# Grouped-query attention whose projections for the next chunk are woven between its own steps

### What is the reference?

```python
# L3 mixer: grouped-query attention, 32 query heads, 8 key/value heads, D = 32
def _L3_attn_ref(x, wq, bq, wk, bk, wv, bv):          # x = layernorm(h)
    xq = (x @ wq + bq).reshape(B, S, H, D)
    xk = (x @ wk + bk).reshape(B, S, KV, D)
    xv = (x @ wv + bv).reshape(B, S, KV, D)
    ...
    q = _rope(xq, cos, sin)
    k = _rope(xk, cos, sin)
    k = jnp.repeat(k, REP, axis=2)
    v = jnp.repeat(xv, REP, axis=2)
    scores = jnp.einsum('bqhd,bkhd->bhqk', q, k) / jnp.sqrt(jnp.float32(D))
    probs = jax.nn.softmax(scores.astype(jnp.float32), axis=-1)
    out = jnp.einsum('bhqk,bkhd->bqhd', probs, v).reshape(B, S, E)
    return out
...
    # L0: softmax attention with a causal mask, 32 heads;  L1: sigmoid attention, 4 heads
    out = jnp.einsum('bhts,bshd->bthd', attn, V)       # the product with the values
```

### What does the change do?

In L3 the projections, the rotary embedding and the layer norm of the next chunk are cut into small pieces (`fill`: a quarter of a projection tile, one rotary tile, and so on) and dealt out by a fixed table (`sched`) between the steps of the attention of the present chunk, on every engine. Queries, keys and values have two sets of buffers for it. The first chunk's projections stand alone before the loop, and the last chunk's attention alone after it. The projection tiles now share one PSUM bank, the transposes another, and rotary, layer norm and value turns a third. The rotary embedding changes: GpSimd multiplies by cosine and sine, TensorE adds the two in PSUM by two fp32 products (identity and rotation), ScalarE copies the high part and VectorE subtracts for the low part; before, it was one fp32 product on TensorE, one multiplication on GpSimd and four operations on VectorE.

In L0, L1 and L3 the products with the values read all 128 rows of both operands in place of 65; the rows behind are cleared once, ahead of each stage, by `clear_rest`.

```diff
+        pt_all = [words(pt_at + i * QT * S, QT * S) for i in range(2)]
+
+        def clear_rest(v, *bufs):
+
+            for x in bufs:
+                x = x[64:P] if len(x.shape) == 2 else x[64:P].rearrange("p a b -> p (a b)") if len(x.shape) == 3 \
+                    else x[64:P].rearrange("p a b c -> p (a b c)")
+                v.memset(x, 0.0).then_inc(V.done(f"clear{V.here}"), 1)
+
...
-                    mm = pe.matmul(out_of(u, j), v_of(u, j), pt_buf[u % 2][:, j * S:(j + 1) * S],
+                    mm = pe.matmul(out_of(u, j), v_of(u, j), pt_all[u % 2][:, j * S:(j + 1) * S],
...
-                                     lambda u, j, q=g - LAG: v_tok[q // 2 % 2][:, (q % 2 * 16 + 4 * u + j) * HD:
+                                     lambda u, j, q=g - LAG: v_all[q // 2 % 2][:, (q % 2 * 16 + 4 * u + j) * HD:
...
-                                mm = pe.matmul(PS[:, O_BANK[m % 5], b * S:(b + 1) * S], v3_tok[b][:, m * P:m * P + P],
-                                               att[:, b, m // 2, :], start=True, stop=True)
+                                mm = pe.matmul(PS[:, O_BANK[m % 5], b * S:(b + 1) * S], v3_all[b][:, m * P:m * P + P],
+                                               att_all[:, b, m // 2, :], start=True, stop=True)
...
+        qs7 = [parts(at, KT, CT) for at in (q0_at, q1_at)]
+        ks7 = [parts(at, 2, CT) for at in (k0_at, k1_at)]
+        s7 = [words(s3_at + i * GH * S, QT, QT, S, rows=S) for i in range(3)]
+        g_ps, r_ps = PS[:, 7, 0:CT], PS[:, 0, 0:CT]
+        pt_ps, o_ps = PS[0:S, 5, 0:QT * S], PS[:, 6, 0:QT * S]
+
+        fill = []
+        for m in range(NQ7):
+            fill += [("gemm", m, i) for i in range(4)]
+            if 1 <= m <= NR7:
+                fill.append(("rope", m - 1, 0))
+            if m == 3:
+                fill.append(("mean", 0, 0))
+            if m == 7:
+                fill.append(("var", 0, 0))
+        fill += [("turn", 0, 0), ("turn", 1, 0)]
+        cost = dict(gemm=0.68, rope=0.9, mean=0.45, var=0.45, turn=0.85)
+        gaps = []
+        for i in range(GROUPS + TAIL):
+            tail = i >= TAIL
+            gaps += [0.75 if i < GROUPS else 0.0] + ([0.45, 0.75, 0.75, 0.75, 0.3] if tail else [0.0] * 5)
+        whole = sum(gaps) + sum(cost[x] for x, _, _ in fill)
+        sched, at, now = [], 0, 0.0
+        for j, piece in enumerate(gaps):
+            now += piece
+            here = []
+            while at < len(fill) and (now < whole * (j + 1) / len(gaps) or j == len(gaps) - 1):
+                here.append(fill[at])
+                now += cost[fill[at][0]]
+                at += 1
+            sched.append(here)
+        assert at == len(fill)
...
+        def project_p(pe, d, p, what, m, i):
+
+            if what == "gemm":
+                w, f = (w_q, m) if m < KT else (w_k, m - KT) if m < NR7 else (w_v7, m - NR7)
+                if i == 0:
+                    if m == 0:
+                        pe.wait_ge(SX.sem, SX.prev("lo", d))
+                        round_before(pe, QA, f"ev{NQ7 - 1}", d)
+                    else:
+                        pe.wait_ge(QA.sem, QA.at(f"ev{m - 1}", d))
+                for k in (2 * i, 2 * i + 1):
+                    for w_part, x_part in ((0, 0), (0, 1), (1, 0)):
+                        mm = pe.matmul(g_ps, w[:, k, w_part, f * P:f * P + P], xs[p][:, x_part, k, :],
+                                       start=k == 0 and w_part + x_part == 0, stop=k == KT - 1 and w_part == 1)
+                if i == 3:
+                    mm.then_inc(QP.done(f"gemm{m}"), 1)
+            elif what == "rope":
+                r_free(pe, what, m, d)
+                pe.wait_ge(QG.sem, QG.at(f"sin{m}", d))
+                pe.matmul(r_ps, ident, tcos[m % 2], start=True, stop=False)
+                pe.matmul(r_ps, const("rotate"), tsin[m % 2], start=False, stop=True).then_inc(QP.done(f"rope{m}"), 1)
+            elif what == "turn":
...
+        def project_a(a, d, p, what, m, i):
+
+            if what == "gemm" and i == 3:
+                a.wait_ge(QP.sem, QP.at(f"gemm{m}", d))
...
+                    dst, b = raw[m % 2], bias("q_b", m) if m < KT else bias("k_b", m - KT)
...
+                    dst, b = vT7[:, m - NR7, :], bias("v_b", m - NR7)
+                a.activation(dst, g_ps, ACT.Identity, bias=b).then_inc(QA.done(f"ev{m}"), 1)
+            elif what == "rope":
+                a.wait_ge(QP.sem, QP.at(f"rope{m}", d))
+                dst = qs7[p][:, m] if m < KT else ks7[p][:, m - KT]
+                a.activation(dst[:, 0], r_ps, ACT.Copy).then_inc(QA.done(f"hi{m}"), 1)
...
+        def project_g(g, d, what, m, i):
+            if what == "gemm" and i == 3 and m < NR7:
+                g.wait_ge(QA.sem, QA.at(f"ev{m}", d))
...
+                for x, dst in (("cos", tcos), ("sin", tsin)):
+                    g.tensor_tensor(dst[m % 2].rearrange("p (b s) -> p b s", b=CB),
+                                    raw[m % 2].rearrange("p (b s) -> p b s", b=CB),
+                                    const(f"{x}_q" if m < KT else f"{x}_k").unsqueeze(1).broadcast_to([P, CB, S]), ALU.mult
+                                    ).then_inc(QG.done(f"{x}{m}"), 1)
...
+        def project_v(v, d, p, nxt, what, m, i):
+
+            if what == "rope":
+                v.wait_ge(QA.sem, QA.at(f"hi{m}", d))
+                dst = qs7[p][:, m] if m < KT else ks7[p][:, m - KT]
+                v.tensor_tensor(dst[:, 1], r_ps, dst[:, 0], ALU.subtract).then_inc(QV.done(f"lo{m}"), 1)
+            elif what == "mean":
+                ln_v2(v, d, nxt, r_ps)
+            elif what == "var":
+                ln_v4(v, d, r_ps)
+                ln_v5(v, d)
+                split_xn(v, d, d, 1 - p)
...
+                for what, m, i in fill:
+                    if (what, m, i) == ("gemm", KT, 0):
+                        pe.wait_ge(WV.sem, WV.at(f"lo{len(units) - 1}"))
+                    project_p(pe, 0, 0, what, m, i)
+
...
-                with pe.Fori(0, NC) as c:
...
-                    pe.wait_ge(SX.sem, SX.prev("lo", c))
-                    for m in range(NQ7 + 2):
...
-                        if m < NQ7:
...
-                            gemm3(pe, PS[:, 1 + m % 4, 0:CT], lambda k, part: w[:, k, part, i * P:i * P + P], of_xs(0)
-                                  ).then_inc(PE.done(f"qkv{m}"), 1)
...
-                    for g in range(GROUPS + LAG):
-                        if g < GROUPS:
-                            scores_p(pe, c, g, True)
-                        if g >= LAG:
-                            values_p(pe, c, g - LAG,
...
+                def attend(c, slot, more):
                     PE.here = 0
+                    if more:
+                        QP.here = 0
+                    for i in range(GROUPS + TAIL):
+                        g = i - TAIL
+                        for k in range(6):
+                            if k == 0 and i < GROUPS:
+                                b, half = i // 2, i % 2
+                                if i == 0:
+                                    pe.wait_ge(QV.sem, QV.at(f"lo{NR7 - 1}", c))
+                                    pe.wait_ge(V.sem, V.prev(f"mask{GROUPS - 1}", c))
+                                else:
+                                    pe.wait_ge(V.sem, V.at(f"mask{i - 1}", c))
+                                for u in range(QT):
+                                    for j in range(4):
+                                        rows = slice(32 * j, 32 * j + 32)
+                                        for q_part, k_part in ((0, 0), (0, 1), (1, 0)):
+                                            mm = pe.matmul(PS[0:S, 1 + j, u * S:(u + 1) * S],
+                                                           qs7[slot][rows, half * QT + u, q_part, b * S:(b + 1) * S],
+                                                           ks7[slot][rows, half, k_part, b * S:(b + 1) * S],
+                                                           start=q_part + k_part == 0, stop=q_part == 1)
+                                mm.then_inc(PE.done(f"S{i}"), 1)
+                            if g >= 0 and 1 <= k <= 4:
+                                u = k - 1
+                                if u == 0:
+                                    pe.wait_ge(G.sem, G.at(f"norm{g}", c))
+                                if u:
+                                    pe.wait_ge(AC.sem, AC.at(f"pt{g}_{u - 1}", c))
+                                elif g:
+                                    pe.wait_ge(AC.sem, AC.at(f"pt{g - 1}_3", c))
+                                else:
+                                    pe.wait_ge(AC.sem, AC.prev(f"pt{GROUPS - 1}_3", c))
+                                for j in range(4):
+                                    mm = pe.transpose(pt_ps[:, j * S:(j + 1) * S], s7[g % 3][:, j, u, :],
+                                                      const("ident", S)[:, 0:S])
+                                mm.then_inc(PE.done(f"P{g}_{u}"), 1)
```

(201 more changed lines are left out.)

113 lines of the change are left out of this document (50 added, 63 removed).

### What did one profiled run look like?

How to read it: one execution, slowest core, us unless ns; L and a number is a source line. 1 busy time by engine, 2 the same in 40 slices (tenths; PEclk the granted TensorE clock), 3 DMA queues, 4 the chain that set the end, 5 groups by cost and what they waited for, 6 DMA issues and landing times. The chain is left out here.

```text
span 5188.1 us, 86777 instructions
## 1 busy us (share of the span) xinstructions
PE 4036.1 (78%) x34338; PEld 3182.7 (61%) x34338; DVE 3360.4 (65%) x3435; ACT 1437.2 (28%) x2628; POOL 1246.1 (24%) x670
## 2 busy tenths in 40 slices
PE   0379888998888978865766676668978888887888
PEld 0267666776666768754444454445767777775666
DVE  8764546545455654466999999995666556664444
ACT  1432223212221113212444444441022222222000
POOL 2321323213230000001555565550012111220000
PEclk9788777887778988777999999989976677667999
DMA  0410000000020000000000000001010000002000
GB/s 24 156 57 26 26 18 10 26 26 26 18 99 17 0 0 0 9 0 37 34 34 33 34 33 34 33 7 64 0 49 2 2 1 2 2 2 78 18 18 26
DMA packets 18205, 140.07 MB, mean 27 GB/s; under 512 B 3772, under 2 KB 4424, under 8 KB 6504
## 3 DMA queue, kind: packets, MB, share of 16 engines
q1 hardware_dynamic: 17896, 135.48, 6.7%
HBM read 109.65 MB, written 24.76 MB: 26 GB/s over the span
## 5 line engine op out<-in xcount | busy, mean ns | idle before, releaser
L325 PE MATMUL banks<-arena 128*128 128x260 bf16 x4864 | 1358.4, 279 | 185.7 <-DVE arena L379 99.5
L326 PE MATMUL banks<-arena 128*128 128x260 bf16 x4864 | 1348.9, 277 | 0.0
L327 PE MATMUL banks<-arena 128*128 128x260 bf16 x4864 | 1348.3, 277 | 0.0
L1559 POOL TENSOR_TENSOR arena<-arena 128x1040 f32<-128x1040 f32 x256 | 629.3, 2458 | 1317.5 <-POOLq L1487 889.6
L1657 PE MATMUL banks<-arena 128*128 128x260 f32 x2048 | 569.2, 427 | 221.4 <-DVE arena L1592 220.6
L325 PEld LDWEIGHTS banks<-arena 128*128 128x128 bf16 x4864 | 476.0, 98 | 292.1 <-issue 156.6
L1657 PEld LDWEIGHTS banks<-arena 128*128 128x128 f32 x2048 | 406.6, 207 | 381.3 <-DVE arena L1592 316.5
L1580 DVE TENSOR_TENSOR_SCAN arena<-banks,arena 128x1040 f32<-128x1040 f32 x256 | 591.7, 2311 | 8.3 <-issue 5.0
L326 PEld LDWEIGHTS banks<-arena 128*128 128x128 bf16 x4864 | 482.8, 99 | 123.8 <-issue 14.5
L1620 ACT ACTIVATE banks<-arena 128x256 f32<-128x256 f32 x1024 | 425.8, 463 | 375.3 <-DVE arena L1580 375.3
L327 PEld LDWEIGHTS banks<-arena 128*128 128x128 bf16 x4864 | 474.9, 98 | 83.1
(11 more groups left out here) (232 smaller groups left out, 5294.7 us busy)
## 6 DMA issues: line engine op xcount, KB each, us to landing
arena<-bc_scratch SPq DMA_DIRECT2D x8, 4160.0 KB, 13.7
arena<-h_scratch SPq DMA_DIRECT2D x16, 1040.0 KB, 4.9
arena<-in_qkv_w SPq DMA_DIRECT2D x12, 1024.0 KB, 4.9
h_scratch<-arena SPq DMA_DIRECT2D x1, 8320.0 KB, 22.4
out_h<-arena SPq DMA_DIRECT2D x8, 1040.0 KB, 3.9
arena<-in_base_w SPq DMA_DIRECT2D x8, 1024.0 KB, 8.0
h_scratch<-arena SPq DMA_DIRECT2D x7, 1040.0 KB, 4.6
arena<-h_scratch SPq DMA_DIRECT2D x1, 7280.0 KB, 21.3
```

Of the source, the lines that this page charges most:

```text
L325: pe.matmul(out, w_of(k, 0), x_of(k, 0), start=first and k == 0, stop=False)
L326: pe.matmul(out, w_of(k, 0), x_of(k, 1), start=False, stop=False)
L327: mm = pe.matmul(out, w_of(k, 1), x_of(k, 0), start=False, stop=last and k == kts - 1)
L1559: g.tensor_tensor(st[i % ST], ux[:, m, :].unsqueeze(1).broadcast_to([P, UN, CT]), words(BC_AT + slot * BC_W + q * UW, UN, CT), ALU.mult).t ...
```

### How long did it take before?

| | before |
|---|---|
| time, median of 3 runs | 5201.69 us (5197.22 to 5202.77) |
| time of the profiled execution | 5190.13 us |
| its span in the trace | 5188.1 us |
| PE busy | 4036.1 us (78%) |
| DVE busy | 3360.4 us (65%) |
| ACT busy | 1437.2 us (28%) |
| POOL busy | 1246.1 us (24%) |
| granted TensorE clock, mean | 0.833 of full speed |

### What happened to the run time?

The edit hardly moved the run time (+0.2%).

| | before | after |
|---|---|---|
| time, median of 17 runs each | 5198.84 us | 5209.07 us |
| ratio, with 95% interval | | 1.002 (1.0012 to 1.0027) |
| span of the profiled execution | 5188.1 us | 5201.7 us |
| PE busy | 4036.1 us | 3975.4 us |
| granted clock, mean | 0.833 | 0.866 |

What follows compares the result with a forecast made beforehand. TensorE was taken to bound both L3 stretches: 5201 - 182 (seven woven rounds, 109 to 83 us) - 15 (L0 and L1) = 5004 us. Range, bounds not stated: upper for a clock between levels, lower for better overlap and faster L0.

Steps and rivals of the forecast that it cites:

- the term of the waits: L3's woven round: single PSUM banks for tiles and transposes leave about 6 us of waits, making 83 us.
- the term of the work: L3's woven round: TensorE needs 44 (projection) + 27 (attention) + 6 (second rotary product) = 77 us.
- The clock of the woven loop would stay near 0.91: L3's woven loop: granted clock stays near the projection stretch's 0.91, against 0.51 in the attention stretch.
- the attention's work would halve with the higher clock: L3's attention: TensorE's work per chunk shrinks from 52 us to about 27 at the projection stretch's clock.
- The second fp32 product of the rotary tiles: L3's rotary tiles: one more TensorE product each adds 10 x 0.6 = 6 us per chunk.
- VectorE would stay below 60 us in a round: L3's woven round: VectorE, busy 67 us before, loses three of four rotary operations per tile, staying below 60.
- Value products that read 128 rows would be worth 15 us, and nothing in L3: 15 us for L0 and L1 together from a possible clock rise; columns streamed unchanged, little expected in L0.
- The other side: Woven loop falls to the lower clock, projections too: a round about 142 us, kernel 5430 us; no chance given.

### Why was the prediction wrong?

**The main cause.** The kernel was forecast at 5004 us and measured at 5209.07, because a woven round of L3's mixer was taken as 77 us of TensorE's work and 6 us of waits, 83 us in all. The seven rounds took 110.7 us on the mean, as long as those of before (109.9): 89.0 us of work and 21.7 us in which TensorE stood still. So the term of the waits was 16 us a round too small, and the term of the work 12. In the round whose waits were counted (110.5 us, 19.7 of them waits for another engine), 15.3 us were transposes of probabilities waiting for ScalarE's copy of the one before. The copies themselves take 0.4 us each; the ones with the long waits stood in ScalarE's stream behind an exponential or a layer norm's square that waited for VectorE. With the exponential moved behind the copies, and nothing else, the kernel took 5110.22 us, 99 us less. With VectorE's softmax operations and the layer norm's square and sum of squares moved too, it took 5073.02 us, 136 us less than the changed kernel; the waits for copies fell from 113.3 to 12.9 us over the kernel. So two thirds of the 205 us between the forecast and the time had gone into the order of the streams, in waits and in the lower clock that came with them, and came back when only the order changed. The 69 us that are left are about seven times the 10 us by which a reordered round, at 93.1 us, still lies above the forecast: 6 of them are work and 4 waits.

A transpose waits for the copy of the one before because all of them share one PSUM bank. Whether a second bank would have taken the waits away as well as the new order did was not tried.

The Trainium skill's page "TensorE: Matmul & The Clock Gate", section "Architectural detail: the array is 16× 32×32, not 1× 128×128", says that ScalarE and VectorE work through their queues strictly in order. The trace agrees: a copy whose transposes ended at 4127.10 us started at 4130.91, right behind the exponential ahead of it.

**The clock of the woven loop would stay near 0.91.** Nearly right: 0.86 to 0.91 in the rounds after, against 0.51 in the attention of before. In part that was luck, as the forecast put it down to the weave alone: woven, but with value products that read 65 rows as before, the rounds ran at 0.78 to 0.85. And the clock fell where TensorE waited: around a wait of 6.57 us it went from 1.00 to 0.50. With the waits mostly gone the rounds ran at 0.96 on the mean.

**TensorE's work would be 77 us in a round.** Too small by 12 us: 89.0 us, and still 83.0 with the streams reordered, at a clock of 0.96. The step that failed is that the attention's work would halve with the higher clock, from 52 us at 0.51 to 27. At the clock that was forecast, 0.91, the proportion itself gives 29 (52 x 0.51 / 0.91), and the work did not follow the proportion. The transposes and value products took 51.1 us a round before, 37.6 us in the changed kernel and 35.1 us reordered: about seven tenths in place of half. Why was not measured. The second fp32 product of the rotary tiles, forecast at 6 us, came to 7.7 (rotary products 6.0 us a round before, 13.7 after).

**VectorE would stay below 60 us in a round.** Right, 54 us, and it misled: what the round lost to VectorE hung on when its operations ran, not on how long it was busy. Reordered it was busy 56 us a round, and the round was 18 us shorter.

**Value products that read 128 rows would be worth 15 us, and nothing in L3.** Wrong. Without the weave they saved about 50 us (5146.86 us with the rows alone, against 5196 us of the kernel before), in the woven kernel 65 us (5273.87 us with 65 rows). In L1 alone the mixer went from 228.0 to 198.3 us: the granted clock of its rounds went from 0.83 to 1.00 with the same number of instructions streaming the same columns. Clearing the rows takes back about 6 us ahead of it. In L3 the rows lifted the woven rounds from 0.78 to 0.85 up to 0.86 to 0.91. In L0, for which the forecast counted little because VectorE was nearly as busy as TensorE there, they gave nothing (1372.0 and 1371.5 us from its table load on ScalarE to that of the next part). The time is as forecast, but the reason was not put to the test: the clock did not rise there (0.80 over L0, before and after).

**What the weave cost.** The four kernels make a square: 5199 us with neither part, 5147 with the rows alone, 5274 with the weave alone, 5209 with both. The weave as it was ordered cost 62 to 75 us, not only in the rounds. Against the rows alone L3's mixer lost 37 us: 18 in the seven rounds, 12 in the first projections, which stand alone and now share one PSUM bank, and 7 in the last attention, whose transposes now share one. That the shared banks are the reason was not tried. 14 us more lie in the last layer part, which the weave does not touch; why was not tried either. With the streams reordered the weave gained 74 us over the rows alone, where 182 were forecast for it.

**The other side.** A loss was forecast only for a clock at the lower level, at 5430 us. That the time could end at no gain with the clock up, by the order of the streams alone, was not among the ways considered.

### What carries over to other kernels?

When two stages are woven together, a sum of busy times leaves out the waits, and a busy time read at one clock need not shrink in proportion at a higher one (51.1 us of transposes and value products went to 35.1, not to half). Walk one round through each in-order stream and ask of every short operation that TensorE waits for what stands ahead of it and what that waits for. Here it paid to put an exponential whose result is needed late behind the copies that free a bank (99 us), and then to reorder the softmax operations on VectorE and put the long layer-norm operations later (37 us more). Look at the granted clock of each stretch before costing products: in a round of L1 the same number of instructions kept TensorE busy for 22.0 us at a clock of 1.00, with 128 rows read, and for 26.9 us at 0.83, with 65.

### What did the runs show of the hardware that was not expected?

Value products that read 128 rows in place of 65, with the rows behind set to zero, ran at a higher granted clock with the same number of instructions and columns. One round of L1's mixer with 65 rows and then one with 128 (the columns: stretch, its length, busy us and instructions of PE, weight loads, DVE, ACT and POOL, granted clock, DMA share, GB/s):

```profile
1964.00:1994.00 30.00, 26.86 (x192) 24.73 (x192) 12.85 (x15) 11.24 (x12) 0.00 (x0) 0.83 0.00 1
```

```profile
1967.20:1992.40 25.20, 21.95 (x195) 20.42 (x193) 12.76 (x15) 11.39 (x12) 0.00 (x0) 1.00 0.00 1
```

TensorE's busy time fell from 26.9 to 22.0 us. With the new reads put back to 65 rows and all else left, the clock of L1's round was 0.83 again, so the clearing is not the reason. In L3's attention, not woven, the rise was from 0.50 to 0.64. Reading 128 rows does not by itself make a high clock: the last attention of the changed kernel reads them too and ran at 0.52, and at 0.86 when the exponential was moved behind the copies. The busy share was no higher (26.86 of 30.00 us, then 21.95 of 25.20), and the number of instructions was the same. Why the clock rose was not measured.
